# Graph network, LSTM windows and masked attention: gated loads, finer stages, doubled residual, part of the small work on GpSimd

## The edit

- The load of stream 1's x moves to the SyncE queue, behind the graph weights. The LSTM weights of windows 1 and 2 are loaded one by one, only after stream 0's x has landed; all later loads (other LSTM weights, transposed x, attention weights, mask) are issued only after stream 1's x has landed.
- The layer-norm stages are split (LA, LG, LV and BN, BG, BV), and so are c (v apart), hl (hw and hl), RC (RC, RW) and OUT (OM, OA), so that other stages can stand between their parts.
- The residual is kept doubled: GpSimd adds the transposed x to itself (XD), X2 is then a plain sum h + 2x, the epsilon is multiplied by 4, and the last sum takes half of it. Five of the eight X2 and five of the six hl stages go to GpSimd.
- The lists of all engines are new. Idle-filling matmuls on zeros (KEEP_WARM) stand elsewhere, and there are 8 of them in place of 7.

```diff
@@ lists of stages, cut
     "tensor": [
-        ("G1", 0, 0), ("B0", 0), ("G2", 0, 0), ("G1", 0, 1), ("C1", 0), ("G3", 0, 0), ("G2", 0, 1), ("G1", 1, 0),
+        ("B0", 0), ("G1", 0, 0), ("G1", 0, 1), ("C1", 0), ("G2", 0, 0), ("G1", 1, 0), ("G2", 0, 1), ("G3", 0, 0),
...
     "gpsimd": [
-        ("PW1", 0, 0), ("PW1", 0, 1), ("PW1", 1, 1), ("PW1", 1, 0), ("W", 1), ("W", 0), ("W", 2), ("PW2", 0, 0),
-        ("PW2", 0, 1), ("PW2", 1, 0), ("PW2", 1, 1),
+        ("PW1", 0, 0), ("PW1", 0, 1), ("PW1", 1, 0), ("PW1", 1, 1), ("W", 0), ("W", 2), ("W", 1), ("XD", 1),
+        ("XD", 0), ("hl", 0, 0), ("hl", 0, 1), ("hl", 0, 2), ("hl", 1, 1), ("hl", 1, 2), ("X2", 0, 2), ("X2", 1, 1),
+        ("X2", 1, 2), ("X2", 1, 0), ("PW2", 0, 0), ("PW2", 1, 0), ("PW2", 0, 1), ("X2", 1, 3), ("PW2", 1, 1),
...
-KEEP_WARM = {("Q", 1, 0): 3, ("PT", 0, 6): 1, ("T1", 1, 1): 2, ("T2", 1, 1): 1}
+KEEP_WARM = {("V", 0, 1): 3, ("T2", 1, 1): 4, ("K", 1, 1): 1}
@@ SyncE
             sp.dma_start(gcn[:], gcn_w).then_inc(gcn_w_in, 16)
+            for b in range(SB):
+                sp.dma_start(xn[:, 1, batch_tiles(b)], x_nat[:, 1, batch_tiles(b)]).then_inc(x_nat_in[1][b], 16)
             sp.dma_start(lstm_bias[:], lstm_b).then_inc(lstm_b_in, 16)
-            sp.dma_start(wih[:, 0:SPLIT_P], wih_t[:, 0:SPLIT_P]).then_inc(wih_in, 16)
+
+            sp.wait_ge(x_nat_in[0][1], 16)
+            for p in range(SPLIT_P):
+                sp.dma_start(wih[:, p], wih_t[:, p]).then_inc(wih_in[p], 16)
             sp.dma_start(whh[:, 0:1], whh_t[:, 0:1]).then_inc(whh_in, 16)
+            sp.wait_ge(x_nat_in[1][1], 16)
             sp.dma_start(wih[:, SPLIT_P:], wih_t[:, SPLIT_P:]).then_inc(wih_rest_in, 16)
@@ GpSimd
+                elif name == "XD":
+                    s = stage[1]
+                    pool.wait_ge(x_t_in, 16)
+                    nc.gpsimd.tensor_tensor(xt[:, s], xt[:, s], xt[:, s], ALU.add).then_inc(twice_ready, 1)
+                elif name == "X2":
+                    s, k = stage[1:]
+                    pool.wait_ge(twice_ready, 2)
+                    pool.wait_ge(h_ready[s], NS if k == QUARTERS - 1 else LAST_OF_P3 + 1)
+                    dst, parts = residual(s, k)
+                    nc.gpsimd.tensor_tensor(dst, *parts, ALU.add).then_inc(x2_ready[s][k], 1)
+                elif name == "hl":
+                    s, i = stage[1:]
+                    pool.wait_ge(whole_ready[s], ordinal("vector", ("hw", s, i)))
+                    hi, lo = output_parts(s, i)
+                    nc.gpsimd.tensor_tensor(as_window(lo), whole_output(s, i), as_window(hi).bitcast(F32), ALU.subtract).then_inc(lower_ready[s][i], 1)
@@ ScalarE
             act.dma_start(adjt[:], adj_t).then_inc(adj_t_in, 16)
-            for b in range(SB):
-                act.dma_start(xn[:, 1, batch_tiles(b)], x_nat[:, 1, batch_tiles(b)]).then_inc(x_nat_in[1][b], 16)
@@ VectorE
-                    stt(out=x2_t[:, s, k // 2, :, k % 2, :], in0=h_t[:, s, :].rearrange("f (w k b) -> f k b w", b=SB, k=QUARTERS)[:, k], scalar=0.5,
-                        in1=xt[:, s, k // 2, :, k % 2, :], op0=ALU.mult, op1=ALU.add).then_inc(x2_ready[s], 1)
+                    dst, parts = residual(s, k)
+                    tt(dst, *parts, ALU.add).then_inc(x2_ready[s][k], 1)
...
-                    tt(y_t[:, s, b, :].rearrange("f (m w) -> f m w", m=PARTS), y_t[:, s, b, :].rearrange("f (m w) -> f m w", m=PARTS),
-                       x2_t[:, s, :, b].rearrange("f m k w -> f m (k w)"), ALU.add).then_inc(y_ready[s], 1)
+                    stt(out=y, in0=x2_t[:, s, :, b].rearrange("f m k w -> f m (k w)"), scalar=0.5, in1=y, op0=ALU.mult,
+                        op1=ALU.add).then_inc(y_ready[s], 1)
```

More of the change, by code:

```diff
@@ L114 @@
     "vector": [
[18 rows of a table removed]
-        ("OUT", 0, 0), ("OUT", 1, 1), ("OUT", 1, 0),
[23 rows of a table added]
     ],
     "gpsimd": [
-        ("PW1", 0, 0), ("PW1", 0, 1), ("PW1", 1, 1), ("PW1", 1, 0), ("W", 1), ("W", 0), ("W", 2), ("PW2", 0, 0),
-        ("PW2", 0, 1), ("PW2", 1, 0), ("PW2", 1, 1),
[3 rows of a table added]
     ],
     "sync": [
-        ("store", 0, 1), ("store", 0, 0), ("store", 1, 1), ("store", 1, 0),
+        ("store", 0, 1), ("store", 1, 1), ("store", 0, 0), ("store", 1, 0),
     ],
 }
-KEEP_WARM = {("Q", 1, 0): 3, ("PT", 0, 6): 1, ("T1", 1, 1): 2, ("T2", 1, 1): 1}
+KEEP_WARM = {("V", 0, 1): 3, ("T2", 1, 1): 4, ("K", 1, 1): 1}
 def ordinal(engine, stage, *kinds):
@@ L281, in graph_block @@
         x_nat_in, x_t_in, adj_t_in, gcn_w_in = [sems(f"x_nat_in{s}_") for s in range(STREAMS)], sem("x_t_in"), sem("adj_t_in"), sem("gcn_w_in")
-        adj_q_in, wih_in, wih_rest_in, whh_in, whh_rest_in, lstm_b_in, qkv_w_in = (
-            sem(n) for n in ("adj_q_in", "wih_in", "wih_rest_in", "whh_in", "whh_rest_in", "lstm_b_in", "qkv_w_in"))
+        wih_in = [sem(f"wih_in{n}") for n in range(SPLIT_P)]
+        adj_q_in, wih_rest_in, whh_in, whh_rest_in, lstm_b_in, qkv_w_in = (
+            sem(n) for n in ("adj_q_in", "wih_rest_in", "whh_in", "whh_rest_in", "lstm_b_in", "qkv_w_in"))
         warm_ready, zeroed, ident_ready = (sem(n) for n in ("warm_ready", "zeroed", "ident_ready"))
@@ L292, in graph_block @@
             sems(n) for n in ("gate_full", "gate_ready", "uv_ready", "c_ready", "tanh_ready", "h_ready"))
-        w_step, h2_hi_ready, h2_lo_ready, lower_step, lower_ready = (
-            sem("w_step"), sems("h2_hi_ready"), sems("h2_lo_ready"), sems("lower_step"), sems("lower_ready"))
-        x2_ready, ln2_step, veps2_ready, rstd2_ready = (
-            sems("x2_ready"), [[sem(f"ln2_step{s}_{n}") for n in range(PARTS)] for s in range(STREAMS)], sems("veps2_ready"), sems("rstd2_ready"))
+        w_step, h2_hi_ready, h2_lo_ready, whole_ready, lower_ready = (
+            sem("w_step"), sems("h2_hi_ready"), sems("h2_lo_ready"), sems("whole_ready"),
+            [[sem(f"lower_ready{s}_{i}") for i in range(P2_FIRST + 1)] for s in range(STREAMS)])
+        twice_ready, x2_ready = sem("twice_ready"), [[sem(f"x2_ready{s}_{k}") for k in range(QUARTERS)] for s in range(STREAMS)]
+        ln2_step, veps2_ready, rstd2_ready = (
+            [[sem(f"ln2_step{s}_{n}") for n in range(PARTS)] for s in range(STREAMS)], sems("veps2_ready"), sems("rstd2_ready"))
         probs_ready, rec_step, rec_ready = sems("probs_ready"), sems("rec_step"), sems("rec_ready")
@@ L343, in of_parity, with whole_output, output_parts, residual @@
             return (as_window(parity_columns(dst, use[1], k)), bank_of(use).rearrange("f (b w k) -> f k w b", b=SB, k=2)[:, k])
+        def whole_output(s, i):
+            return window(s, i) if i < P1_STEPS else as_window(h_step[:, s, 0:STEPS[i][2]])
+        def output_parts(s, i):
+            return (parity_columns(a, s, i) if i < P1_STEPS else b[:, s, 0:STEPS[i][2]] for a, b in ((p1_hi, step_hi), (p1_lo, step_lo)))
+        def residual(s, k):
+            return x2_t[:, s, k // 2, :, k % 2, :], (h_t[:, s, :].rearrange("f (w k b) -> f k b w", b=SB, k=QUARTERS)[:, k], xt[:, s, k // 2, :, k % 2, :])
         def cell_slot(i):
@@ L376, in _ @@
                 name, s, b = stage
-                sp.wait_ge(y_ready[s], ordinal("vector", ("OUT", s, b)))
+                sp.wait_ge(y_ready[s], ordinal("vector", ("OA", s, b)))
                 sp.dma_start(out[:, s, b, :], y_t[:, s, b, :]).then_inc(stored, 16)
@@ L393, in _ @@
                     n = stage[1]
-                    src, loaded = ((wih[:, 0], wih_in), (wih[:, 1], wih_in), (whh[:, 0], whh_in))[n]
+                    src, loaded = ((wih[:, 0], wih_in[0]), (wih[:, 1], wih_in[1]), (whh[:, 0], whh_in))[n]
                     pool.wait_ge(loaded, 16)
@@ L398, in _ @@
                     nc.gpsimd.tensor_tensor(w_lo[:, n], src, w_hi[:, n].bitcast(F32), ALU.subtract).then_inc(w_step, 1)
+                elif name == "XD":
[13 more added lines that the diff above has]
+                    nc.gpsimd.tensor_tensor(as_window(lo), whole_output(s, i), as_window(hi).bitcast(F32), ALU.subtract).then_inc(lower_ready[s][i], 1)
                 elif name == "PW1":
                     s, b = stage[1:]
-                    pool.wait_ge(veps1_ready[s], ordinal("vector", ("LA", s, b)))
+                    pool.wait_ge(veps1_ready[s], ordinal("vector", ("LV", s, b)))
                     nc.gpsimd.tensor_tensor(rstd1[:, s, batch_tiles(b)], veps1[:, s, batch_tiles(b)], minus_half[:, batch_tiles(b)],
@@ L406, in _ @@
                     tiles = slice(SB * part, SB * part + SB)
-                    pool.wait_ge(veps2_ready[s], ordinal("vector", ("BN", s, part)))
+                    pool.wait_ge(veps2_ready[s], ordinal("vector", ("BV", s, part)))
                     nc.gpsimd.tensor_tensor(rstd2[:, s, tiles], veps2[:, s, tiles], minus_half[:, tiles], ALU.pow).then_inc(rstd2_ready[s], 1)
@@ L495, in _ @@
                         if not FIRST[i]:
-                            pe.wait_ge(lower_ready[s], ordinal("vector", ("hl", s, k)))
+                            pe.wait_ge(lower_ready[s][k], 1)
```

(96 more changed lines are left out.)

## The computation

```python
def lstm_last(Wih, Whh, b, xs):            # xs [N, p, 128]; gates i, f, g, o
    for x_t in xs: g = x_t @ Wih.T + h @ Whh.T + b; c = sig(f)*c + sig(i)*tanh(g_); h = sig(o)*tanh(c)
    return h
# x (32, 256, 128), adj (256, 256), all f32
h = relu(layernorm(x))
h = relu(adj @ (h @ Wg0 + bg0)); h = relu(adj @ (h @ Wg1 + bg1))
for p in 1..4:                             # windows of p rows; the last row of each is replaced
    h[:, p-1::p] = lstm_last(Wih[p-1], Whh[p-1], bih[p-1] + bhh[p-1], windows_of(h, p))
x = x + h
q, k, v = split(relu(layernorm(x)) @ W)    # 4 heads of 32
x = x + softmax(q k^T / sqrt(32) + mask(adj == 0)) v
```

## Where the time went without the edit

| what | value |
|---|---|
| median of 2 runs | 96.43 us (96.12 to 96.74) |
| profiled execution | 95.57 us, span of its slowest core 93.7 us |
| spans of the other seven cores | 91.2 to 92.0 us |
| mean granted clock, core 1 (profiled) | 0.979; the others 0.998 to 1.000 |
| TensorE matmul busy | 83.6 us (89%) |
| VectorE, ScalarE, GpSimd busy | 69.7, 63.9, 11.8 us |
| chain that ended last | PE 62%, ACT 15%, DVE 10%, DMA 6%, issue 3%, POOL 2% |

### Profiler output for the unedited kernel

How to read it: one execution, slowest core, us unless ns; L and a number is a source line. 1 busy time by engine, 2 the same in 40 slices (tenths; PEclk the granted TensorE clock), 3 DMA queues, 4 the chain that set the end, 5 groups by cost and what they waited for, 6 DMA issues and landing times.

```text
span 93.7 us, 2026 instructions; the slowest of 8 cores (91.2 to 93.7 us)
## 1 busy us (share of the span) xinstructions
PE 83.6 (89%) x619; PEld 69.1 (74%) x619; DVE 69.7 (74%) x274; ACT 63.9 (68%) x204; POOL 11.8 (13%) x21
## 2 busy tenths in 40 slices
PE   4935999999999899999999999999698994999960
PEld 1302798898999799999999998767466873866720
DVE  1039849268799985846987888774989999999980
ACT  0503460258798959787867878373999999999910
POOL 3005689500000000000020000220002000000000
PEclk9996599999999999999999999999999999999998
DMA  0899997000000000000000000000000000002022
GB/s 15 219 250 173 304 416 268 12 0 3 7 0 0 3 0 0 0 7 0 0 0 0 7 0 0 3 0 0 3 0 0 7 0 0 0 0 66 0 94 74
DMA packets 2602, 4.53 MB, mean 48 GB/s; under 512 B 416, under 2 KB 1568, under 8 KB 2592
## 3 DMA queue, kind: packets, MB, share of 16 engines
q1 hardware_dynamic: 2160, 3.88, 13.8%
q10 hardware_dynamic: 432, 0.52, 1.7%
HBM read 3.88 MB, written 0.52 MB: 47 GB/s over the span
## 4 chain that ended last, share of the span: by engine, by line
PE 62%; ACT 15%; DVE 10%; DMA 6%; issue 3%; POOL 2%; DVEq 0%; ACTq 0%
PE gate_ps L506 11%; PE gate_ps L541 9%; PE gate_ps L503 6%; ACT probs L687 6%; DMA xn<-x_nat 6%; ACT gate L658 5%; PE work_ps L454 4%; PE work_ps L473 4%; PE gate_ps L593 3%; PE gate_ps L581 2%; PE work_ps L613 2%; PE work_ps L593 2%; PE gate_ps L520 2%; PE work_ps L561 2%; ACT tanh_c L665 2%
## 5 line engine op out<-in xcount | busy, mean ns | idle before, releaser
L658 ACT ACTIVATE gate<-gate_ps,gate_bias 128x128 f32<-128x128 f32 (+2 forms) x78 | 26.5, 415 | 7.1 <-PE gate_ps L541 4.8
L506 PE MATMUL gate_ps<-h_t,wih 128*128 128x128 f32 (+1 forms) x104 | 16.9, 296 | 0.0
L687 ACT ACTIVATE probs<-probs,neg_max 128x256 f32<-128x256 f32 x32 | 15.9, 503 | 0.0
L506 PEld LDWEIGHTS gate_ps<-h_t,wih 128*128 128x128 f32 x104 | 14.7, 189 | 0.6 <-issue 0.4
L541 PE MATMUL gate_ps<-h_step,whh 128*128 128x128 f32 (+1 forms) x80 | 12.8, 295 | 0.0
L541 PEld LDWEIGHTS gate_ps<-h_step,whh 128*128 128x128 f32 x80 | 10.8, 190 | 0.8 <-issue 0.3
L665 ACT ACTIVATE tanh_c<-cell 128x256 f32<-128x256 f32 (+2 forms) x22 | 7.9, 362 | 3.1 <-DVE cell L791 2.1
L408 POOL TENSOR_TENSOR rstd<-veps,minus_half 128x2 f32<-128x2 f32 x4 | 2.8, 690 | 50.3 <-DVE veps L714 50.3
L687 ACT ACTIVATION_READ_ACCUMULATOR probs<-probs,neg_max 128x1 f32 x32 | 6.2, 195 | 0.0
L637 ACT ACTIVATE h_nat<-h_nat,rstd 128x128 f32<-128x128 f32 x8 | 2.7, 394 | 5.0 <-POOL rstd L402 5.0
L859 DVE CUSTOM_DVE_ANT_0 probs<-work_ps,mask 128x256 f32<-128x256 f32 x16 | 6.0, 421 | 0.0
(11 more groups left out here) (144 smaller groups left out, 192.2 us busy)
## 6 DMA issues: line engine op xcount, KB each, us to landing
wih<-wih_t SPq DMA_DIRECT2D x2, 512.0 KB, 9.8
whh<-whh_t SPq DMA_DIRECT2D x1, 512.0 KB, 10.9
xt<-x_t SPq DMA_DIRECT2D x1, 512.0 KB, 11.2
out<-y_t SPq DMA_DIRECT2D x4, 128.0 KB, 1.8
adjt<-adj_t ACTq DMA_DIRECT2D x1, 256.0 KB, 5.7
xn<-x_nat SPq DMA_DIRECT2D x2, 128.0 KB, 5.7
xn<-x_nat ACTq DMA_DIRECT2D x2, 128.0 KB, 6.3
gcn<-gcn_w SPq DMA_DIRECT2D x1, 256.0 KB, 6.4
```

The source lines that it names most:

```text
L506: last = mm(gate_ps[s][:, part, at:at + n], wih[:, p - 1, g, :], window(s, i), start=first, stop=FIRST[i], skip_group_check=True)
L658: nc.scalar.activation(gate[:, s, i % 2, g, 0:n], gate_ps[s][:, part, at:at + n], ACT.Tanh, bias=gate_bias[:, p - 1, g:g + 1], scale=(1.0 ...
L687: last = nc.scalar.activation(probs[:, s, stage[2], qt, :], probs[:, s, stage[2], qt, :], ACT.Exp, scale=-1.0, bias=neg_max[:, s, b, qt, h ...
```

## On the chip

Run time went up by 1.7%.

The changed kernel takes 97.61 us (median of 28 runs, 95.84 to 103.21), the kernel before 96.44 us (26 runs, 94.53 to 98.21). The ratio is 1.0171, 95% interval 1.0133 to 1.0210: slower by 1.3 to 2.1%, some 1.6 us. The ratio compares fast executions only, since in some executions the cores of one die get a lower clock and take longer; medians and ranges are of all, so they lie nearer to each other (1.2%).

What follows compares the result with a forecast made beforehand. TensorE was taken to bound the kernel; 0.8 us (first x), 0.3 us (clock) and 1.2 us (attention part), less 0.2 us for an extra filler, made 2.1 us off 96.4: 94.3 us, between 92.2 and 96.9 us.

Steps and rivals of the forecast that it cites:

- TensorE bounds the kernel: Whole kernel: TensorE's matmuls are busy for 83.6 of 93.7 us, so time can come only from start, attention holes or tail.
- In the LSTM stretch the relief is worth nothing, as TensorE is full: LSTM stretch: TensorE is busy 17.94 of 18 us, so taking work off VectorE was to gain nothing there.
- the rival with the small chance: GpSimd's remainders and residual sums reach TensorE later or slow VectorE, start unchanged: 97.2 us; slower had chance 0.1.
- The relief of VectorE, 4 us: VectorE: five remainders of about 0.43 us and five residual sums of about 0.38 us leave it, 4 us in all.
- A remainder on GpSimd: On GpSimd: a 128x512 sum takes 1.27 us, so a remainder was to take half of that.
- The first x lands 0.8 us earlier: Start of the kernel: with the large weights held back, the first x was to land 0.8 us earlier.
- the held-back weights: Start of the kernel: these weights were said to be needed only near 19 us, leaving room to load them later.
- The 0.3 us of clock: First graph matmuls: they ran at a granted clock of 0.5 to 0.6; some 0.3 us of that was to come back.
- The gain in the attention part: Attention part: new orders and VectorE's relief were to close about 1.2 us of some 3 us that TensorE waits.
- The way to the other side: GpSimd's sums reach TensorE later or slow VectorE, and the start stays unchanged: 97.2 us; slower had chance 0.1.

## Afterwards

### Why the prediction was wrong

The kernel was forecast to gain 2.1 us (94.3 us, range 92.2 to 96.9). It took 97.61 us against 96.44 before, and by the ratio it is slower by 1.7%. The main cause is that sums on GpSimd slow VectorE down while they run. With the ten moved sums cut to one column, the time from the first matmul of the two-row windows to the end was 70.07 us; with full-size sums that nobody waits for put behind them it was 71.10 us; the changed kernel has 71.26 us and the kernel before 69.69 us. So of the 1.6 us that this part lost about 1.0 us is GpSimd's load beside VectorE, some 0.2 us that the results come later, and 0.4 us is what is left without the sums.

The parts do not simply add up, though. The same stretch with every combination: old lists and all sums on VectorE 70.01 us, old lists and ten sums on GpSimd 71.41, new lists and all sums on VectorE 71.67, new lists and ten sums on GpSimd 71.26. Moving the sums cost 1.4 us in the old lists and gave back 0.4 us in the new ones, which by themselves had cost 1.7. Either half of the change costs about 1.5 us alone, and both together cost no more than one of them.

Step by step:

- **That TensorE bounds the kernel held.** It is busy for 88% of the span. The loss is new idle time in it: in the stretch from 32 to 50 us it was busy all 18.00 us on a core before and 17.46 after, from 50 to 60 us 9.75 and 8.97. Of the chain of work that ended last, VectorE had 10% before and has 17% now.
- **"In the LSTM stretch the relief is worth nothing, as TensorE is full" was the step that failed.** The sum took the move as worth nothing in that stretch and put no price on what GpSimd's sums take from VectorE; that stood only in the rival with the small chance. But a full engine has only holes to get. TensorE's queue in that stretch is fed by a chain of gate, cell, tanh and output with little slack, and the move lengthened its links: a cell update went from 0.42 to 0.70 us and the product behind it from 0.42 to 0.72 us beside a GpSimd remainder of 0.74 to 0.86 us. At 50 us, beside three residual sums, VectorE's next three operations took 1.70 us in place of 0.75; TensorE then waited 0.41 us for the output behind them, a hole that is not there when these sums are cut to one column: the matmul that starts at 52.45 us, 2.50 us after the one behind the hole before, starts 1.92 us after it there. The Trainium skill, page "SBUF — State Buffer", section "Who interferes with whom", says that a VectorE instruction with two SBUF inputs contends with a GpSimd instruction that reads SBUF, and calls the contention an exclusive lock. The trace agrees: the slowed cell update and product read two SBUF tensors each, both started while a GpSimd sum was running, and each ended 0.27 to 0.28 us after that sum ended; operations with one input in PSUM kept their 0.42 us beside the same sums.
- **The relief of VectorE, 4 us, was mis-sized.** On the pages its busy time fell by 0.9 us (69.7 to 68.8). In the median of the eight cores it was 69.4 us before, 69.1 after, and 67.5 with the ten sums cut to one column: 1.6 us of the missing relief is the slowing by these sums. With them back on VectorE in the new lists it was 70.9, so another 1.5 us comes with the rest of the change, the doubling of x beside VectorE among it. A remainder on GpSimd was put at half of 1.27 us and took 0.74 to 0.86.
- **"The first x lands 0.8 us earlier" failed.** VectorE's first operation on it starts at 4.67 us (median of eight cores), 4.65 us before; over all six profiles with gated loads the median is 4.2 to 4.8 us, with old loads 4.65 and 4.79. The graph layers behind it did come forward: the first LSTM matmul starts at 15.76 us, at 16.72 us with the new orders and the old loads, and at 16.53 us before (other runs with new orders and gated loads have 15.69 to 16.44). Five microseconds later the gain is gone: the two-row windows start at 22.26 us, with old loads at 22.20, before at 21.72. On seven of eight cores TensorE waits 0.5 to 1.9 us in between for stream 1's second graph layer. There VectorE does a cell update and the mask while GpSimd doubles x (core 0):

```profile
17.29 0.73 DVE L836 SCALAR_TENSOR_TENSOR cell<-gate 128x256 f32<-128x256 f32 x1
17.94 1.26 DVE L762 TENSOR_SCALAR mask<-mask 128x512 f32<-128x512 f32 x1
19.12 0.41 DVE L805 TENSOR_TENSOR y_nat<-gate_ps,bias 128x256 f32<-128x256 f32 x1
```

```profile
16.70 2.22 POOL L431 TENSOR_TENSOR xt<-xt 128x512 f32<-128x512 f32 x2 [0.42 <-DMA xt<-x_t]
```

  The mask took 1.26 us where the kernel before needs 0.42, and on another core it waited 1.37 us for its own load. With old loads TensorE's wait is there on two of eight cores only. Nor were the held-back weights needed only near 19 us: GpSimd began to split them at 11.8 to 12.6 us before. So gating was worth nothing in sum: with the old loads the ratio stayed at 1.017. In every one of the seven profiles with x doubled on GpSimd the two-row windows start later than in the one of the kernel before (medians 22.03 to 23.21 us against 21.72). Landings scatter by more than that between cores, and no kernel without the doubling was timed, so whether the doubling costs time there is not shown. The 0.3 us of clock did not show either. In each profile one core of eight ran the stretch from 7 to 12 us at a low granted clock (0.66 before, 0.68 after), each time the one that became the slowest, so the slow first stretch was still there.
- **The gain in the attention part was 0.4 us, not 1.2.** From the first score matmul to the end it takes 30.0 us, 30.4 before; 0.4 us of the work that had stood there, one of stream 1's projections, now stands ahead of it. So nothing clear is left of that term.
- **The way to the other side had been named, with its time.** Slowing of VectorE by GpSimd and a start that brings nothing were to give 97.2 us; it is 97.61. Half of it came out so: the start brought nothing and the slowing is what cost. That the number is close is in part luck, as the new lists were no part of that rival and cost about as much alone. The profile of the kernel before could hardly have priced it: in it no VectorE operation of 256 columns with two inputs in SBUF starts during a GpSimd sum, and the small GpSimd operations (128x2, 0.69 us) leave VectorE's of 0.29 us as they are.

The new orders by themselves are not acquitted. With the sums cut to one column the kernel still is at 1.010 (1.006 to 1.015), and this part of it 0.4 us longer than before, though VectorE has 4 us less to do. (The single columns still keep GpSimd busy for 2 us.) The old lists with all sums on VectorE are 0.3 us longer than before too, so that part of it may belong to what both share (the split stages, the doubled residual); this was not taken apart. The new lists do suit GpSimd's sums better than the old: 71.26 us in that part against 71.41, and a ratio of 1.017 against 1.033. Put back on VectorE within the new lists, the sums cost still more (71.67 us, ratio 1.030).

### What to carry to other kernels

Price a move to GpSimd by three terms: what leaves VectorE, how late the result comes, and what VectorE's operations lose that run beside it. Here the third, some 0.3 us for an operation that starts during a sum and up to 0.6 us for one that starts with it, took back 1.6 of the 4 us moved. Where TensorE is full, look at how much slack the chain has that feeds it: here the new lists and the move each lengthened it by some 1.5 us alone. Such parts are best timed in all four combinations, as here neither the lists nor the move can be judged from one of them. And when testing such a move, full-size sums on memory that nobody waits for part the load from the lateness, which putting the work back does not.

### What the runs showed of the hardware

- A VectorE operation of 0.42 us (128x256, f32, two inputs in SBUF) that starts during a GpSimd sum ends 0.28 to 0.29 us after the sum does. So in the changed kernel it takes 0.70 to 0.73 us beside a remainder, in other runs 0.54 to 1.02 us, and up to 1.28 us beside the doubling of x. With one input in PSUM it stays at 0.42 us. A scaling in place of 128x512 f32, 0.42 us by itself, takes 1.26 us beside two GpSimd sums of 128x512.
- The slowing seems to go both ways: a GpSimd remainder of 128x256 takes 0.74 us where VectorE is idle at its start (28.77 us on core 0) and 0.86 us where it starts during a VectorE operation with two inputs in SBUF (25.96 us). A sum of one column takes 0.18 to 0.31 us.
- Holding back some 2.7 MB of loads did not bring the first 128 KB load in earlier: its first use stayed at 4.67 us in the median (4.65 before; 4.2 to 4.8 us in six profiles with the loads held back).
